# A graph layer with mixer and experts on one core: open edges of a chunk carried into the next chunk's sort, 440 gathers in place of 512

## The chip, the cores and the metric

The kernel runs on one core of one Trainium2 chip. The metric is the device time of one execution in microseconds (us), the median of several runs. The times of before are the median of 3 runs.

## The reference

```python
xn = _layernorm(x)                                    # 3125 x 256
# graph part: 53125 edges (src = row, dst = column)
support = xn @ weight
msgs = support[dst] * edge_weight[:, None]
gnn = segment_sum(msgs, src, 3125) + b
# mixer: linear attention with 8 heads over all rows, then a small MLP
q, k, v = split(xn @ Wqkv.T);  q, k = elu(q) + 1, elu(k) + 1
t = (q @ (k.T @ v)) / (q @ sum(k) + 1e-6)
x1 = layer_norm(t + xn, g1, b1)
mix = layer_norm(gelu(x1 @ W1.T + b1) @ W2.T + b2 + x1, g2, b2)
x = x + gnn + mix
# experts: top 2 of 16, hidden 512, on layernorm(x), then a layer norm
x = x + ffn(_layernorm(x))
```

## The kernel before

**Tiles.** The 3125 rows of x are 25 tiles of 128 rows (`TT`, `NB`: a tile is a bucket too). Everything up to the experts lies in SBUF as `xa`, one slice of 256 columns for each tile.

**The edges must be sorted by bucket.** They lie in an edge table of 128 partitions and 416 columns (`EC`). The kernel gives each edge a place in a list in which the edges of a bucket fill tiles of 128, pads the last tile of each bucket, and then treats a tile of the list as one message: POOL gathers 128 rows of `support` by an indirect DMA into `g[:, k]` (L426), DVE builds a 128x128 selection `sel` from the edges' rows and weights (`select`, L876), PE multiplies the two (`message`, L1437), and DVE adds the product to the bucket's tile of `xa` (`add`, L945). The number of the bucket is read from `btab` into a register.

**Chunks.** The table is sorted in 4 chunks of 104 columns. Each chunk pads each of its 25 buckets, so it takes up to 128 tiles (`ST`), and all of them are worked through, filled or not: 4 x 128 = 512 messages. The places come from DVE in the steps `buckets`, `bucket_counts`, `bucket_starts`, `running_places` (one scan over 25 x 106 numbers of 16 bits), `own_places`, `places`, and `tile_table` fills `btab`; PE makes two small products between them. The sort itself is one product for each column: DVE makes two one-hot tables, `L` and `O` (`onehot`, L795), ACT scales `O` by weight and by edge number (`values`, L511 and L513), PE multiplies them into the bank `bsort` (`sort`, L1401). When a chunk is done, `records` copies the bank into `rec` and `reci`, from which `window` and `indices` make the input of the selections and gathers.

**Turns.** The order is written by hand, one stream for each engine, with semaphores between them. The front sorts chunk 0, makes xn and `support`, and counts chunk 1. Then PE runs the first 3 tiles (`FRONT`) of the keys, queries and values by themselves: `KQ`, `V_`, `KVQ`, with ACT's `elu_parts` and DVE's `kq_` between them. After that come 32 turns of 16 messages (`U`). Turns 0 to 23 also sort the next chunk, 13 columns each. Turns 0 to 10 ("passing turns") carry two tiles of `KQ`, `V_`, `KVQ`; DVE's `kq_` of them stands at steps 2 and 9 of the turn (`PASS1_AT`), PE's `KQ` at steps 0 and 7. Turn 11 begins with `kv_sums`. Turns 11 to 23 carry one tile of the mixer each (`start_0` to `finish_3` on DVE), turns 24 to 31 two, in halves of 8 messages (`half_step`). Step k of a turn on DVE has `select`, perhaps a one-hot, and `add(k - 2)`.

**What couples the engines.** A message on PE waits for its gather, for its selection, and on each even step until all but the last few products were added (`message_added`, at most 6 products are open while the sort runs); an add waits for its product and for the add before. A gather waits for its quarter of `idxw`, which waits until the 4 messages that used these slots a turn ago are done:

```python
def indices(turn, q, at):
    after(dve, "message_product", turn * U + (q + 1) * QU - 1 - U)
    v.tensor_copy(idxw[:, q * QU:(q + 1) * QU], reci[:, 2, ds(at * U + q * QU, QU)]).then_inc(s["indices_ready"], 1)
```

The first quarter of the indices of a new chunk can only be made after `records`, at step 9 of the last turn of a chunk. After the messages come the statistics and the router, the expert tiles, and the last norm; none of that is touched.

## Time and profile before

| | us |
|---|---|
| median of 3 runs | 1157.58 (1156.99 to 1158.98) |
| profiled execution, its own time | 1158.93 |
| its span, first to last instruction | 1156.6 |
| first gather | 123.17 |
| first message on PE | 135.47 |
| last add of a message ends | 806.9 |

Starts in a timeline count from the first instruction of the span. A row of the timeline can merge several instructions of one line (x4), and its duration is then theirs together. DVE and PE overlap the end of one instruction with the start of the next, so what an instruction costs its engine is the distance to the next start where they stand back to back, and this is a little less than its duration. The mean granted clock of TensorE over the execution was 0.938 of full speed.

### The profile page before, as it was taken

To read this page: it belongs to the slowest core of one execution; us is meant where nothing else is said; L and a number is where in the kernel's file an instruction comes from. 1 tells how busy PE (TensorE), PEld (TensorE's weight loads), DVE (VectorE), ACT (ScalarE), POOL (GpSimd) and SP (SyncE) were. 2 spreads that over 40 slices of the span, in tenths; PEclk is the share of its full clock that TensorE was granted. 3 is DMA by queue.
4 is the path that set the end of the run, shared out by engine and by line. 5 is a ranking of instruction groups with operands and counts; after the bars stand their busy time and mean duration, and the time that the engine had idled before them with its cause. 6 is when DMAs were issued, how large, how long until landed. Compare 5 with 4: busy or idle time off the path is not lost.

```text
span 1156.6 us, 20110 instructions
## 1 busy us (share of the span) xinstructions
PE 943.0 (82%) x4866; PEld 761.0 (66%) x4866; DVE 855.5 (74%) x2660; ACT 553.5 (48%) x1536; POOL 685.6 (59%) x685
## 2 busy tenths in 40 slices
PE   0898899899998788898898888878259999999910
PEld 0586677676676566676676566657139999999900
DVE  8968478878778999798897788877924555455567
ACT  0886655455554565566564354442613333333323
POOL 0000567777577777777777777774025655655546
PEclk9999999999999999899999899999559999999965
DMA  6032334344434343544446665535536777777563
GB/s 223 28 117 71 97 105 119 93 115 115 89 114 124 98 121 112 121 116 148 143 133 145 173 183 172 174 105 93 169 105 187 208 208 214 215 211 202 183 243 103
DMA packets 101326, 164.69 MB, mean 142 GB/s; under 512 B 17251, under 2 KB 69581, under 8 KB 101122
## 3 DMA queue, kind: packets, MB, share of 16 engines
q0 software_dynamic: 30720, 83.99, 27.8%
q1 hardware_dynamic: 70530, 79.81, 21.0%
q8 instruction: 32, 0.52, 0.2%
q14 instruction: 44, 0.36, 0.1%
HBM read 139.03 MB, written 24.72 MB: 142 GB/s over the span
## 4 chain that ended last, share of the span: by engine, by line
PE 44%; DVE 18%; issue 13%; POOL 10%; DMA 9%; DVEq 3%; ACT 2%; SPq 0%; POOLq 0%; ACTq 0%
PE bank L1603 10%; POOL g L426 10%; PE bank L1611 9%; DMA g<-support,idxw 7%; PE bank L1401 7%; PE bank L1437 7%; DVE xa L945 3%; PE bank L1377 2%; DVE sel L876 2%; PE bank L1371 2%; PE bank L1594 1%; DVE O L795 1%; PE bank L1586 1%; DVE nmr L1310 1%; PE bank L1458 1%
## 5 line engine op out<-in xcount | busy, mean ns | idle before, releaser
L426 POOL DMA_INDIRECT g<-support,idxw x512 | 509.5, 995 | 287.5 <-DVE idxw L873 148.2
L1437 PE MATMUL bank<-g,sel 128*128 128x256 f32 x1024 | 315.7, 403 | 77.5 <-DMA g<-support,idxw 58.2
L1437 PEld LDWEIGHTS bank<-g,sel 128*128 128x128 f32 x1024 | 181.5, 195 | 153.0 <-DMA g<-support,idxw 101.3
L1401 PE MATMUL bank<-OV,L 128*128 128x256 f32 x832 | 240.8, 391 | 17.1 <-ACT OV L513 13.8
L945 DVE TENSOR_TENSOR xa<-xa,bank 128x256 f32 x512 | 211.4, 413 | 48.0 <-PE bank L1437 35.8
L1401 PEld LDWEIGHTS bank<-OV,L 128*128 128x128 f32 x832 | 158.7, 194 | 48.2 <-ACT OV L513 23.1
L876 DVE TENSOR_SCALAR sel<-cs,win 128x128 f32<-128x128 f32 x512 | 176.7, 361 | 7.8 <-issue 6.8
L511 ACT ACTIVATE OV<-O,wt 128x128 f32<-128x128 f32 x416 | 159.8, 390 | 31.5 <-DVE O L795 31.4
L513 ACT ACTIVATE OV<-O,eid 128x128 f32<-128x128 f32 x384 | 149.4, 389 | 0.0
L644 ACT ACTIVATE hT<-bank,b1s 128x128 f32<-128x128 f32 x256 | 73.2, 368 | 147.9 <-PE bank L1603 147.9
L1603 PEld LDWEIGHTS bank<-x2T,w1c 128*128 128x128 f32 x1024 | 126.5, 195 | 3.2
L1603 PE MATMUL bank<-x2T,w1c 128*128 128x128 f32 x1024 | 126.8, 278 | 0.0
L1611 PE MATMUL bank<-w2s,hT 128*128 128x256 f32 x512 | 120.9, 379 | 0.0
L440 POOL DMA_INDIRECT y_rows<-yo,si x64 | 63.5, 992 | 91.0 <-DVE gi L1244 55.3
L1259 DVE SCALAR_TENSOR_TENSOR yo<-bank,ws,zo 128x256 f32<-128x256 f32 x64 | 30.9, 483 | 100.4 <-PE bank L1611 100.4
L435 POOL DMA_INDIRECT gx<-xn,gi x64 | 62.9, 983 | 68.0 <-DVE gi L1244 52.3
L1611 PEld LDWEIGHTS bank<-w2s,hT 128*128 128x128 f32 x512 | 92.4, 190 | 9.9
L795 DVE TENSOR_TENSOR L<-bank,lohi 128x512 f32<-128x512 f32 (+1 forms) x96 | 69.8, 727 | 5.9 <-PE bank L1401 5.1
L795 DVE TENSOR_TENSOR O<-bank,lohi 128x512 f32<-128x512 f32 (+1 forms) x96 | 69.4, 723 | 0.0
L565 ACT ACTIVATE x1T<-bank,colsb 128x128 f32<-128x128 f32 x25 | 11.4, 458 | 92.0 <-PE bank L1449 92.0
L1264 DVE COPY w1c<-w1s 128x1024 f32 x64 | 44.2, 693 | 13.3 <-PE bank L1603 12.7
L557 ACT ACT_TABLE_LOAD x26 | 33.4, 1283 | 35.2 <-DVE sm L913 35.1
(246 smaller groups left out, 1225.4 us busy)
## 6 DMA issues: line engine op xcount, KB each, us to landing
w2s<-in_w SPq DMA_DIRECT2D x64, 512.0 KB, 4.1
g<-support,idxw POOLq DMA_INDIRECT x512, 2.9
w1s<-in_w SPq DMA_DIRECT2D x16, 512.0 KB, 4.7
mr<-mixrec SPq DMA_DIRECT2D x25, 256.0 KB, 2.9
w1s<-y_rows SPq DMA_DIRECT2D x4, 1024.0 KB, 10.2
mixrec<-qT SPq DMA_DIRECT2D x25, 128.0 KB
xn<-u SPq DMA_DIRECT2D x5, 640.0 KB, 3.8
mixrec<-xr SPq DMA_DIRECT2D x12, 256.0 KB, 2.2
```

Source lines behind the costliest of these rows:

```text
L426: pool.indirect_dma_start(out=g[:, j, :], out_offset=None, in_=support[:, :], in_offset=bass.IndirectOffsetOnAxis(ap=idxw[:, j:j + 1], axi ...
L440: pool.indirect_dma_start(out=y_d[:, :], out_offset=bass.IndirectOffsetOnAxis(ap=si[:, k:k + 1], axis=0), in_=yo[:, k, :], in_offset=None) ...
L511: last = A(OV[:, j, 0, :], O[:, b, r, :], ACT.Copy, scale=wt[:, ds(turn * SORT + j, 1)])
L513: last = A(OV[:, j, 1, :], O[:, b, r, :], ACT.Copy, scale=eid[:, ds(turn * SORT + j, 1)])
L644: last = A(hT[:, k % 2, c, :], B[1 + k % 2][:, c * P:(c + 1) * P], ACT.Relu, bias=b1s[:, ds(e * 4 + c, 1)])
L795: last = TTo(dst_, biota[:, 0:P].unsqueeze(1).broadcast_to([P, n, P]), lohi[:, tab, ds(turn * SORT + j0, n)].unsqueeze(2).broadcast_to([P, ...
L876: TS(sel[:, k, :], iota, win[:, 1, k:k + 1], win[:, 0, k:k + 1], ALU.is_equal, ALU.mult).then_inc(s["selections"], 1)
L945: TTo(xt(b), xt(b), region(turn, k), ALU.add).then_inc(s["message_added"], 1)
L1401: mm(bsort[:, 0:2 * P], L[:, j, :], OV[:, j, :, :].rearrange("p a b -> p (a b)"), start=False, stop=False, skip_group_check=True).then_inc ...
L1437: mm(region(turn, k), sel[:, k, :], g[:, k, :], start=True, stop=True).then_inc(s["message_product"], 1)
L1603: last = mm(B[1 + k % 2][:, f * P:(f + 1) * P], w1c[:, k % 2, c * F + f * P:c * F + (f + 1) * P], x2T[:, k % 2, c * P:(c + 1) * P], start= ...
L1611: last = mm(B[5 + k % 2][:, 0:D], hT[:, k % 2, c, :], w2s[:, k, c, :], start=(c == 0), stop=(c == 3))
```

## The change

The chunks become (104, 64, 64, 64, 64, 56) columns. Of a chunk only whole tiles go into the list. The tile that a bucket leaves open is carried: its edges are put at their places in the next chunk's sort by one more product (`carried`), and the next chunk's counts start from them (`car`). The sorted bank is therefore copied (`raw_copy`) and multiplied twice: by `into_list`, which picks the whole tiles (`list_product`), and by `into_next`. The list is one list for all chunks, of fixed length `MSG` = 440: 27 turns of 16 and a last one of 8. A chunk's part of it starts at a place that is read from `gtab` into a register (`list_start`). Sorted are 16 columns a turn, in one-hots of 4 columns, in turns 0 to 19; each chunk takes 4 turns (`SPAN`). `FRONT` is 5 in place of 3 tiles, so that the passing turns are 0 to 9; turns 10 to 15 carry one mixer tile, turns 16 to 27 two. A chunk's steps are written at fixed places of its 4 turns.

```diff
-NCH = 4
-CC = EC // NCH
-ST = (CC * P + NB * (P - 1)) // P
+CHUNKS = (104, 64, 64, 64, 64, 56)
+NCH = len(CHUNKS)
+CO = tuple(sum(CHUNKS[:c]) for c in range(NCH + 1))
+CC = CHUNKS[0]
+SHORT = 3
+EL = EC - (EC * P - NE) // SHORT
+LIST = CO[NCH - 1] + P
-SORT = CC // (ST // U)
-BATCH = ((0, 5), (5, 9), (9, 13))
+MSG = -(-((NE + NB * (P - 1)) // P) // HU) * HU
+TURNS, LASTU = divmod(MSG, U)
+SORT = 16
+BW = 4
+FB = CC // BW
+SPAN = 4
+SORT_TURNS = -(-(EC - CC) // SORT)
+HALF_TURN = 16
-FRONT = 3
+FRONT = 5
...
             def bucket_starts(c):
                 after(dve, "counts_product", c)
                 total, beyond = bcount[c][:, c_total:c_total + NB], bcount[c][:, c_beyond:c_beyond + NB]
-                TS(pad[:, :], total, float(P - 1), None, ALU.add)
-                dve.drain()
-                v.tensor_copy(nbi[:, :], pad[:, :])
+                ends = c == NCH - 1
+                Mv = view(M, c)
+                if c == 0:
+                    v.tensor_copy(xs[:, :], total)
+                else:
+                    TTo(xs[:, :], total, car[:, :], ALU.add)
+                dve.drain()
+                TS(nbi[:, :], xs[:, :], float(P - 1) if ends else 0.0, None, ALU.add)
                 dve.drain()
                 TS(nbi[:, :], nbi[:, :], 7, 7, ALU.arith_shift_right, ALU.arith_shift_left)
                 dve.drain()
-                v.tensor_copy(pad[:, :], nbi[:, :])
+                if ends:
+                    v.tensor_copy(pad[:, :], nbi[:, :])
+                else:
+                    v.tensor_copy(whole[:, :], nbi[:, :])
+                    dve.drain()
+                    TTo(car[:, :], xs[:, :], whole[:, :], ALU.subtract)
+                    dve.drain()
+                    TS(opn[:, :], car[:, :], kc[:, 8:9], 0.0, ALU.is_gt, ALU.add, accum_out=kc[:, 3:4])
+                    dve.drain()
+                    STT(pad[:, :], opn[:, :], float(P), whole[:, :], ALU.mult, ALU.add)
                 dve.drain()
                 v.tensor_tensor_scan(endb[:, 0:NB], pad[:, :], pad[:, :], 0.0, ALU.add, ALU.bypass)
-                TTo(upto[:, :], total, pad[:, :], ALU.subtract)
+                TTo(upto[:, :], xs[:, :], pad[:, :], ALU.subtract)
                 dve.drain()
                 TTo(upto[:, :], beyond, upto[:, :], ALU.add)
-                TS(pad[:, :], endb[:, 0:NB], cs[:, C_SLOT:C_SLOT + 1], 0.0, ALU.is_le, ALU.add, accum_out=endb[:, 31:32])
...
+                if not ends:
+                    STT(list_at[:, c:c + 1], open_[:, c:c + 1], -FAR, kc[:, 7:8], ALU.mult, ALU.add)
+                    v.tensor_copy(gtab[0:1, c + 1:c + 2], kc[0:1, 10:11])
+                if c > 0:
+                    STT(next_at[:, c - 1:c], open_[:, c - 1:c], FAR, kc[:, 9:10], ALU.mult, ALU.add)
+                dve.drain()
+                last = TS(dcol[:, c % 2, :], iota, list_at[:, c:c + 1], tile_b[:, c:c + 1], ALU.is_equal, ALU.mult)
...
-            def onehot(turn, b):
-                j0, j1 = BATCH[b]
-                n = j1 - j0
-                after(dve, "sort_product", turn * SORT + j1 - 1 - SORT)
-                for tab, dst_ in ((0, L[:, j0:j1, :]), (1, O[:, b, 0:n, :])):
-                    last = TTo(dst_, biota[:, 0:P].unsqueeze(1).broadcast_to([P, n, P]),
-                               lohi[:, tab, ds(turn * SORT + j0, n)].unsqueeze(2).broadcast_to([P, n, P]), ALU.is_equal)
+            def onehot(i):
+                a, j = i * BW, i * BW % SORT
+                after(dve, "sort_product", a + BW - 1 - SORT)
+                for tab, dst_ in ((1, L[:, j:j + BW, :]), (0, O[:, j:j + BW, :])):
+                    last = TTo(dst_, biota[:, 0:P].unsqueeze(1).broadcast_to([P, BW, P]),
+                               lohi[:, tab, a:a + BW].unsqueeze(2).broadcast_to([P, BW, P]), ALU.is_equal)
...
+            def raw_copy(c):
+                after(dve, "chunk_sorted", c)
+                TS(into_list[:, :], iota, list_at[:, c:c + 1], None, ALU.is_equal)
+                if c < NCH - 1:
+                    TS(into_next[:, :], iota, next_at[:, c:c + 1], None, ALU.is_equal)
+                v.tensor_copy(rawT[:, :], bsort[:, 0:2 * P])
+                dve.drain()
+                dve.sem_inc(s["raw_copied"], 1)
+
             def records(c):
-                after(dve, "chunk_sorted", c)
-                v.tensor_copy(reci[:, 0, :], bsort[:, P:2 * P])
-                v.tensor_copy(rec[:, 0, :], bsort[:, 0:P])
-                dve.drain()
+                at = 0 if c == 0 else list_start(c)
+                after(dve, "list_sorted", c)
+                v.tensor_copy(reci[:, 0, :], bsort[:, 3 * P:4 * P])
+                v.tensor_copy(rec[:, 0, ds(at, P)], bsort[:, 2 * P:3 * P])
+                dve.drain()
+                dve.sem_inc(s["records_ready"], 1)
                 TS(reci[:, 1, :], reci[:, 0, :], P - 1, None, ALU.bitwise_and)
-                TS(reci[:, 2, :], reci[:, 0, :], 7, None, ALU.arith_shift_right)
-                dve.drain()
-                v.tensor_copy(rec[:, 1, :], reci[:, 1, :]).then_inc(s["records_ready"], 1)
-                dve.drain()
...
+            def counting(turn):
+                span, at = divmod(turn, SPAN)
+                c, passing = span + 2, turn < KV_TURN
+                if c >= NCH:
+                    return ()
+                plan = {0: ((7, buckets), (9, bucket_counts)),
+                        1: ((2, bucket_starts), (11, running_places)) if passing else ((7, bucket_starts), (14, running_places)),
+                        2: ((2, tile_table), (5, own_places), (12, places)) if turn <= KV_TURN else ((3, own_places), (7, tile_table), (12, places))}
+                return tuple((k, lambda f=f: f(c)) for k, f in plan.get(at, ()))
+
+            def sorted_records(turn):
+                c, at = divmod(turn, SPAN)
+                if at != 0 or not 0 < c < NCH:
+                    return ()
+                return (0, lambda: raw_copy(c)), (4, lambda: records(c))
...
+            def list_product(c):
+                after(pe, "raw_copied", c)
+                for k in range(2):
+                    last = mm(bsort[:, (2 + k) * P:(3 + k) * P], rawT[:, k * P:(k + 1) * P], into_list[:, :], start=True, stop=True)
+                last.then_inc(s["list_sorted"], 1)
+
+            def carried(c):
+                mm(bsort[:, 0:2 * P], into_next[:, :], rawT[:, :], start=False, stop=False, skip_group_check=True)
...
-                        for j in range(SORT):
-                            if k == (j * HU // SORT if closes else j):
-                                sort(sort_turn, j)
+                    if begins and k == 2:
+                        list_product(c)
+                    if begins and k == 5:
+                        after(pe, "records_ready", c)
+                        if c < NCH - 1:
+                            sort_open()
+                            carried(c)
+                    for j in range(n):
+                        if k == (6 + j * 10 // SORT if begins else j):
+                            sort(CC + turn * SORT + j)
+                    if n and (turn == SORT_TURNS - 1 or at == SPAN - 1) and k == n - 1:
+                        sort_close()
```

**DVE, the bucket starts of a chunk in a passing turn.** Before, these twelve rows and a last one on `M` stand between two selections (`pad`, `nbi`, `upto`, `endb` are tables of 25 numbers):

```order
L714 TENSOR_SCALAR pad<-bank 128x25
L716 CAST nbi<-pad 128x25
L718 TENSOR_SCALAR nbi<-nbi 128x25
L720 CAST pad<-nbi 128x25
L722 SCALAR_TENSOR_TENSOR endb<-pad 128x25
L723 TENSOR_TENSOR upto<-bank,pad 128x25
L725 TENSOR_TENSOR upto<-bank,upto 128x25
L726 TENSOR_SCALAR pad,endb<-endb,cs 128x25
L729 TENSOR_TENSOR upto<-upto,endb 128x25
L730 TENSOR_SCALAR endb<-endb 128x1
L732 TENSOR_TENSOR M<-upto,nb_ 128x25
L733 TENSOR_SCALAR dcol<-cs,endb 128x128
```

Now 32 rows stand in the same place (step 2 of the second turn of a chunk); these are the first twelve, the rest ends with the two `dcol`:

```order
L771 TENSOR_TENSOR xs<-bank,car 128x25
L773 TENSOR_SCALAR nbi<-xs 128x25
L775 TENSOR_SCALAR nbi<-nbi 128x25
L780 CAST whole<-nbi 128x25
L782 TENSOR_TENSOR car<-xs,whole 128x25
L784 TENSOR_SCALAR opn,kc<-car,kc 128x25
L786 SCALAR_TENSOR_TENSOR pad<-opn,whole 128x25
L788 SCALAR_TENSOR_TENSOR endb<-pad 128x25
L789 TENSOR_TENSOR upto<-xs,pad 128x25
L791 TENSOR_TENSOR upto<-bank,upto 128x25
L792 TENSOR_SCALAR dump,endb<-endb,cs 128x25
L794 TENSOR_TENSOR dump<-endb,pad 128x25
```

The starts have grown from 13 instructions to 31 or 32, most of them with a `drain` between.

**DVE, the start of turn 4 (a chunk is sorted).** Before, `records` stands at step 9 of a chunk's last turn (turns 7, 15 and 23), with the window and the first indices of the next chunk behind it:

```order
L859 CAST reci<-bank 128x128
L860 COPY rec<-bank 128x128
L862 TENSOR_SCALAR reci<-reci 128x128
L863 TENSOR_SCALAR reci<-reci 128x128
L865 CAST rec<-reci 128x128
L869 COPY win<-rec 128x32
L873 COPY idxw<-reci 128x4 x2
```

Now, at step 0 of turns 4, 8, 12, 16 and 20:

```order
L962 TENSOR_SCALAR into_list<-cs,list_at 128x128
L964 TENSOR_SCALAR into_next<-cs,next_at 128x128
L965 COPY rawT<-bank 128x256
L990 TENSOR_SCALAR sel<-cs,win 128x128
L905 TENSOR_TENSOR L<-bank,lohi 128x512
L905 TENSOR_TENSOR O<-bank,lohi 128x512
L990 TENSOR_SCALAR sel<-cs,win 128x128
L1080 TENSOR_LOAD btab
L898 SCALAR_TENSOR_TENSOR kq<-Er,Rr 128x512
```

and at step 4 of the same turn the records, with the place in the list in a register:

```order
L874 TENSOR_LOAD gtab
L972 CAST reci<-bank 128x128
L973 ISA
L973 COPY rec<-bank 128x128
L976 TENSOR_SCALAR reci<-reci 128x128
L977 REGISTER_ALU
L977 TENSOR_SCALAR rdst<-reci 128x128
L979 ISA
L979 COPY rec<-reci 128x128
```

The copy and its two pickers are new, and the records stand four steps into a turn whose gathers don't need them.

**PE, from the end of the front to the first message.** Before, three tiles stand between the closing product of the sort (L1404) and the first message (L1437); the last of them:

```order
L1377 MATMUL bank<-wAs,xT 128x512 x2
L1383 MATMUL bank<-wAs,xT 128x256 x2
L1391 MATMUL bank<-vs,kq 128x129 x2
L1393 MATMUL bank<-cs,kq 128x128 x2
L1397 MATMUL bank<-zeros 128x256
L1437 MATMUL bank<-g,sel 128x256
L1401 MATMUL bank<-OV,L 128x256
```

Now five tiles stand there, and before them `list_product` behind the closing product; the beginning:

```order
L1526 MATMUL bank<-zeros 128x256
L1519 MATMUL bank<-into_list,rawT 128x128 x2
L1548 MATMUL bank<-zeros 128x256 x2
L1489 MATMUL bank<-wAs,xT 128x512 x2
L1495 MATMUL bank<-wAs,xT 128x256 x2
L1503 MATMUL bank<-vs,kq 128x129 x2
L1505 MATMUL bank<-cs,kq 128x128 x2
```

Two tiles have moved from the turns to the time before the first message, and `list_product` waits there for DVE's copy.

## Rows read from the trace of the kernel before

**Rows 1.** The page, part 4: the chain that ended last, by engine.

```profile
PE 44%; DVE 18%; issue 13%; POOL 10%; DMA 9%; DVEq 3%; ACT 2%; SPq 0%; POOLq 0%; ACTq 0%
```

**Rows 2.** Timeline of POOL: first gathers of turns 0, 11 and 24, and the last.

```profile
123.17 1.14 POOL L426 DMA_INDIRECT g<-support,idxw  x1 [121.18 <-DVE idxw L873]
...
366.19 0.95 POOL L426 DMA_INDIRECT g<-support,idxw  x1 [0.30 <-issue]
...
634.69 1.02 POOL L426 DMA_INDIRECT g<-support,idxw  x1 [0.30 <-issue]
...
798.06 0.94 POOL L426 DMA_INDIRECT g<-support,idxw  x1 [0.30 <-issue]
```

**Rows 3.** The page, part 5: the gathers (busy us, mean ns, idle before).

```profile
L426 POOL DMA_INDIRECT g<-support,idxw x512 | 509.5, 995 | 287.5 <-DVE idxw L873 148.2
```

**Rows 4.** Windows, turns 16 to 23 and 24 to 31: us, then busy of PE, PEld, DVE, ACT, POOL.

```profile
473.30:634.70 161.40, 142.38 (x658) 110.12 (x658) 136.12 (x449) 97.03 (x264) 122.36 (x129) 0.98 0.48 136
634.70:805.00 170.30, 140.55 (x689) 102.56 (x688) 135.05 (x509) 69.85 (x115) 125.61 (x128) 0.94 0.56 150
```

**Rows 5.** The chain in order of time, 57 to 120 us: start, us, what.

```profile
57.28 2.16 PE bank L1401 x10
...
90.27 6.08 DVEq L743
```

**Rows 6.** Timeline of PE: the second FRONT tile, and the first message.

```profile
125.94 1.88 PE L1377 MATMUL bank<-wAs,xT 128*128 128x512 f32 x4
...
135.47 0.59 PE L1437 MATMUL bank<-g,sel 128*128 128x256 f32 x2
```

**Rows 7.** Timeline of DVE, a passing turn (turn 5) from kq to kq.

```profile
236.51 0.69 DVE L787 SCALAR_TENSOR_TENSOR kq<-Er,Rr 128x512 f32<-128x512 f32 x1 [2.52 <-ACT Rr L494]
...
241.91 1.51 DVE L744 TENSOR_TENSOR S<-S,M 128x2600 int16<-128x2600 int16 x1
...
244.31 0.68 DVE L795 TENSOR_TENSOR L<-bank,lohi 128x512 f32<-128x512 f32 x1
...
256.46 0.69 DVE L787 SCALAR_TENSOR_TENSOR kq<-Er,Rr 128x512 f32<-128x512 f32 x1 [2.22 <-ACT Rr L494]
```

**Rows 8.** Timeline of DVE, 9 to 27 us: the steps of chunk 0.

```profile
9.06 1.51 DVE L703 TENSOR_TENSOR M<-key,number 128x2600 int16<-128x2600 int16 x1
10.64 2.86 DVE L707 TENSOR_REDUCE nb_<-M 128x25 f32<-128x2600 int16 x1
...
14.09 0.18 DVE L714 TENSOR_SCALAR pad<-bank 128x25 f32<-128x25 f32 x1 [0.32 <-PE bank L1343]
14.35 0.18 DVE L716 CAST nbi<-pad 128x25 int32<-128x25 f32 x1
...
17.01 5.68 DVE L740 TENSOR_TENSOR_SCAN S<-M 128x2650 int16<-128x2650 int16 x1
...
24.36 2.10 DVE L752 TENSOR_TENSOR S<-S 128x1248 int16<-128x1248 int16 x4
```

**Rows 9.** Timeline of DVE and POOL, 217 to 225 us: a scan and a gather.

```profile
217.73 5.68 DVE L740 TENSOR_TENSOR_SCAN S<-M 128x2650 int16<-128x2650 int16 x1
...
218.17 5.99 POOL L426 DMA_INDIRECT g<-support,idxw  x1 [0.30 <-issue]
```

**Rows 10.** Timeline of DVE, 301 us: the records of chunk 1.

```profile
301.11 0.28 DVE L859 CAST reci<-bank 128x128 int32<-128x128 f32 x1
...
302.42 0.18 DVE L869 COPY win<-rec 128x32 f32<-128x32 f32 x1
```

**Rows 11.** Timeline of POOL, 303 us: the first gather of chunk 1 (turn 8).

```profile
303.46 0.94 POOL L426 DMA_INDIRECT g<-support,idxw  x1 [6.60 <-DVE idxw L873]
```

**Rows 12.** Waits of DVE in 145 to 345 us: total, times, longest.

```profile
DVE kq L787 <- ACT Rr L494: 28.9, 10, 4.5
```

**Rows 13.** Waits of PE in 145 to 345 us: total, times, longest.

```profile
PE bank L1437 <- DVE xa L945: 12.2, 9, 3.0
```

**Rows 14.** Timeline of DVE, 805 us: the last two adds of the messages.

```profile
805.92 0.98 DVE L945 TENSOR_TENSOR xa<-xa,bank 128x256 f32 x2 [2.15 <-PE bank L1437]
```

More of the change, by code:

```diff
@@ L428, in _ @@
             pool.wait_ge(s["support_stored"], 1)
-            with pool.Fori(0, NCH * (ST // U)) as turn:
+            with pool.Fori(0, TURNS) as turn:
                 for j in range(U):
                     gather(j, turn)
+            for j in range(LASTU):
+                gather(j, TURNS)
             def token_rows(m, k):
@@ L532, in _, with later @@
                 qT_copy(t)
-            for j in range(*BATCH[0]):
-                values(TL, j)
+            values(FB)
+            def later(turn, n):
+                i = FB + turn * (SORT // BW) + n
+                if i < EC // BW:
+                    values(i)
             def front_act(turn):
@@ L828, in _ @@
             tile_table(0)
[L829 to L830 removed]
+            for i in range(FB):
+                onehot(i)
                 if i < len(x_parts):
@@ L932, in _, with turn_dve @@
             regs = [dve.alloc_register(f"bucket{k}") for k in range(U)]
-            def turn_dve(turn, at, base, sort_turn, start, finish, follow, chunk=None, tiles=(), step=None, late=0):
+            def turn_dve(turn, start=None, finish=None, tiles=(), step=(), late=0):
+                count = U if turn < TURNS else LASTU
+                coming = 0 if turn == TURNS else LASTU if turn == TURNS - 1 else U
                 def add(k, mixed=False, also=None):
@@ L945, in add @@
                     TTo(xt(b), xt(b), region(turn, k), ALU.add).then_inc(s["message_added"], 1)
-                then = {"turn": at + 1, "chunk": 0, None: None}[follow]
-                for k in range(U):
+                for k in range(count):
                     if k in PASS1_AT and tiles:
                         kq_(tiles[PASS1_AT.index(k)])
-                    if step is not None:
-                        for at_, f in step:
-                            if k == at_:
-                                f()
+                    for at_, f in step:
+                        if k == at_:
+                            f()
@@ L972, in turn_dve @@
-                    if follow is not None and k == HU + 1:
-                        after(dve, "selections", turn * U + U - 1)
-                        window(then)
-                        if follow == "chunk":
-                            indices(turn + 1, 0, then)
-                        indices(turn + 1, 1, then)
-                    if follow == "turn" and k == QU + 1:
-                        indices(turn + 1, 0, then)
-                    if follow is not None and k == 3 * QU + 1:
-                        indices(turn + 1, 2, then)
@@ L982, in turn_dve @@
-                    if follow is not None and k >= HU + 2:
+                    if k == 1 and count > HU:
+                        dve.load(regs[HU:U], btab[0:1, turn * U + HU:turn * U + U])
+                    if k == HU + LAG and coming:
+                        dve.load(regs[0:HU], btab[0:1, turn * U + U:turn * U + U + HU])
+                    if k == HU + 1 and coming:
+                        after(dve, "selections", turn * U + U - 1)
+                        window(turn + 1)
+                    for q, at_ in ((0, QU + 1), (1, HU + 1), (2, 3 * QU + 1)):
+                        if k == at_ and q * QU < coming:
+                            indices(turn + 1, q)
@@ L983, in turn_dve @@
+                    if coming and k >= HU + 2:
                         if k == HU + 2:
-                            after(dve, "window_ready", turn + 1)
+                            dve.drain()
                             select(0)
@@ L1003, in turn_dve @@
                         finish_3(finish, turn * U + k - LAG)
-                add(U - 2)
-                if sort_turn is not None:
-                    onehot_ahead(sort_turn, 2)
-                add(U - 1)
-                if follow is not None:
-                    indices(turn + 1, 3, then)
+                add(count - 2)
+                add(count - 1)
+                if coming == U:
+                    indices(turn + 1, 3)
             v.memset(sm[:, 16:18], 1.0)
             for b in range(2):
-                onehot(TL, b)
+                onehot(FB + b)
+            raw_copy(0)
             records(0)
@@ L1017, in _ @@
             for q in range(4):
-                indices(0, q, 0)
-            after(dve, "window_ready", 0)
+                indices(0, q)
+            dve.drain()
             for k in range(HU):
```

434 lines of the change are left out of this document (244 added, 190 removed).

## The prediction

> **What bounds the kernel now.** I read the chain by engine first: PE has 44% of it, DVE 18%, POOL 10% and DMA 9% [rows 1]. That is a mixture of stages, so the timeline of POOL comes next. It cuts the span in three: a front up to the first gather at 123.17, the messages, and everything behind the last add, which ends at 806.9 [rows 2, 14]. The rest, 349.7 us, is not touched. The profiled execution took 1158.93 us, 2.3 more than its span and 1.35 more than the median of 1157.58; I work in the span and take the difference over to the median.
>
> The messages are POOL's. A gather keeps it 0.95 to 1.0 us, and about 0.3 us of issue lies before the next one, so it starts one every 1.25 us [rows 2, 3]: 20.0 us for a turn. From the first gather of turn 11 to that of turn 24 the 208 gathers take 268.5 us, 20.65 a turn, 5.4 of it in one stall beside a scan [rows 2]. 512 gathers are worth 640 us, and first to last take 675.
>
> **What the second engine has.** The change removes gathers but adds DVE work, so DVE's load must be priced. In turn 5 two `kq` in equal places of successive turns start 19.95 apart [rows 7]. Of this DVE idled 2.2 at the second one, and 1.7 belong to a chunk's `own_places` and table. That leaves **16.0 us** of a passing turn's own work, four below POOL. A mixer turn with its sort has 136.1/8 = **17.0**, a half-turn pair without a sort 135.05/8 = 16.9, of which some 1.0 are biases added once: **15.9** [rows 4]. So DVE has 3 to 4 us a turn of cover, and nothing that fits into it costs time.
>
> **The change, part by part.**
>
> *Fewer messages.* 72 gathers less, worth 72 x 1.25 = 90 us if POOL stays the bound.
>
> *Sixteen columns a turn instead of 13.* Two one-hots of four columns start 0.6 apart (0.68 busy, and they overlap) [rows 7], 0.3 a column: +0.9 us on DVE. Passing turn 16.9, mixer turn 17.9, and I add 0.6 for idle issue that the busy sum misses: 18.5. A half-turn pair with a sort: 15.9 + 16 x 0.3 = 20.7. On PE a product of 256 columns takes 0.43 (ten passes in 2.16) [rows 5]. A passing turn has 16 messages, 16 sorts and two tiles of about 3.3 each (`KQ` 1.73, `V_` 0.86, the rest 0.7, counted in columns at that pace): 20.4, where it had 19.1. So PE is just above POOL too.
>
> *The chunk's steps.* They occur once in 4 turns and no longer once in 8. Scaled from 104 to 64 columns, from the steps of chunk 0 [rows 8]: `buckets` 1.5 to 0.95, the reduce and counts 3.1 to 2.15, the scan 5.68 to 3.65, `own_places` 1.5 to 1.0 [rows 7], `places` 4.0 (2.1 for its additions and seven small instructions behind them) to 3.3, since the small ones hardly shrink, the table 0.6 with its register. The starts have 13 instructions in 2.92 us before [rows 8]; a drained one costs 0.26 (14.09 to 14.35). Now 31 or 32 stand there, 13 or 14 times with a drain and 18 without at about half the price, an estimate: 3.5 + 2.4 = **5.9**. `raw_copy` I take as 0.95 (two selections, one copy of 256), and `records` takes 1.3 [rows 10], plus a register load: 2.8. Together **20.4 us per chunk**, 5.1 a turn. Bounds: if the small instructions without a drain cost nothing, 18; if all cost a drained one, 23.
>
> *Sum on DVE.* In turns 0 to 9: 16.9 x 10 + 54.5 (chunk 2 without a joint 17.6, chunk 3 20.9, chunk 4 up to its scan 16.0) = 223.5. That is above POOL's 200 and PE's 204: **DVE becomes the bound**. Turns 10 to 15: 18.5 x 6 + 4.9 (rest of chunk 4) + 2.5 (`kv_sums`, sixteen small copies at 0.13 and its waits, so far covered) + 17.9 (chunk 5, 56 columns) = 136.3. Turns 16 to 19: 20.7 x 4 + 2.8 = 85.6.
>
> *Coupling.* Engines that are close to each other don't hide each other fully. Before, in ten turns, PE waited 12.2 us for adds and DVE 28.9 for `kq` [rows 12, 13]. The second wait exists since DVE catches up with PE; when DVE is late it goes. I add 1 us a turn in turns 0 to 15, and 2 in turns 16 to 19, where three engines stand near 20: DVE 20.7, PE about 20.4 (16 + 16 products, two mixer tiles of 3.3), ACT 18 (69.85/8 = 8.7 for two tiles, and 0.6 a column, which is what one tile leaves of 97.0/8) [rows 4]. At no coupling at all it is 24 us less, the low end.
>
> *The front.* `bucket_starts(0)` is longer on the path, +1.9. Chunk 1's steps are on it too, the DVE gap of 6.08 us at 90.27 in the chain [rows 5]: starts +3.0, scan -2.1. The closed sort waits for `raw_copy` and `list_product`: +1.5. Two more FRONT tiles: a tile takes 4.55 us, from 125.94 to 135.04 two, and the product at 135.47 follows [rows 6]: +9.1. It is a chain through ACT and DVE, so none of it is hidden. First message: 135.5 + 13.4 = **148.9**. The passing turn that this saves was under POOL's cover.
>
> *The chunk joint.* POOL waited 6.6 us for the first indices of chunk 1, because these need `records` [rows 11]. The list is a turn ahead, so this goes. It is inside the 675 and not a gain apart.
>
> *Gathers under DVE.* A scan of 5.68 us stretches the gather beside it from 0.95 to 5.99 [rows 9]. Four scans of 3.5 now stand in the turns where two of 5.7 stood. As long as DVE is the bound POOL has the time; were POOL the bound, it would be 12 us and not 10. The Trainium skill (SBUF — State Buffer, Who interferes with whom) says that a two-input DVE operation keeps GpSimd only from reading, and infers that writing descriptors goes on beside it. By that these gathers would not stretch; the trace says otherwise for both scans, and I go by the trace. By the page's rule the POOL-bound rival below would be 12 us faster, and my own sum the same.
>
> *The end.* At turn 20 POOL has filled its slots, some 12 gathers ahead. 108 are left at 1.275, 138 us, and the last add ends 8.8 after the last gather starts, as before [rows 2, 14]: 146.
>
> *Sum:* 148.9 + (223.5 + 10) + (136.3 + 6) + (85.6 + 8) + 146 = **764.3** against 806.9: -42.6. So the span becomes 1114, and the median **1115 us**. Of the 90 us, half comes through.
>
> **Rivals.**
>
> *POOL stays the bound* (my DVE steps are dear by half, or the slots smooth them). First gather 123.2 + 4.4 = 127.6, 440 x 1.25 = 550, a stall of 14 in turn 0 because the first message comes late, 12 for scans, 8 of small ones as before, 8.8 at the end: 720. That is -87: 1071 us. For it: DVE idles in every turn now. Against: 16.9 + 5.1 is over 20.
>
> *Joints stall again.* PE may sort on only after `records_ready` at step 5, and DVE copies only a closed bank. If each of five joints costs the 6.6 of before, it is 33 us more: 1148.
>
> *The wait at `kq` stays beside the work: slower or equal.* DVE then idles 2.5 us more in each of the 20 sorting turns, as its waits before (28.9 in ten turns) [rows 12]: +50, 1165. It decides from 2.1 us a turn. For it: PE has 20.4 and can't run ahead, and `kq` stands two steps behind `KQ` as before. Against: after the starts (5.9 us) PE has up to six products of lead, and the wait needs DVE to be the faster one.
>
> **How the numbers follow.** DVE-bound as summed, with the bounds of the steps (2.4 for each of four chunks, either way) and of the coupling (24 less, 30 more), 1078 to 1150: 0.80; the joints' 1148 are in it and get 0.05 of their own. POOL-bound, below 1078: 0.10. Coupling that eats all: 0.05. The range 1078 to 1150 leaves out 0.15. A difference below 0.2%, 2.3 us, can't be told from no change here. Faster 0.94, same 0.01, slower 0.05.
>
> **What would show it.** POOL: gathers of turns 0 to 19 with waits for `idxw`, 22 to 25 us a turn, heavier in every second turn of a chunk (starts and scan, 26), and 20.0 to 20.5 a turn from turn 20. DVE: hardly any wait at `kq` in turns 1 to 2 of a chunk, over 90% busy in turns 0 to 19. PE: first message near 149; waits for adds well above 12 us. Starts of a chunk: 5.9 us. No wait of POOL near 6 us at a joint. I am wrong if POOL starts a gather every 1.25 us through turns 0 to 15, or if turns 16 to 19 take over 25 us each.

## The result

The changed kernel takes **1155.44 us** (median of 17 runs, 1149.41 to 1158.87), the kernel before 1158.76 (17 runs). The ratio is 0.9962, 95% interval 0.9947 to 0.9977: faster by 0.4%, where I had forecast 3.7% (1115) and a range that ended at 1150. Of the 90 us that 72 gathers are worth, 3 came through.

The profiled execution has a span of 1152.6 us. **The page of the changed kernel**, the chain by engine and the groups that answer to [rows 1, 3]:

```profile
PE 53%; DVE 24%; issue 9%; ACT 5%; DMA 4%; DVEq 4%; POOL 2%; SPq 0%; POOLq 0%; ACTq 0%
...
L461 POOL DMA_INDIRECT g<-support,idxw x440 | 443.7, 1008 | 348.9 <-DVE idxw L987 235.7
L1559 PE MATMUL bank<-g,sel 128*128 128x256 f32 x880 | 270.9, 403 | 67.4 <-DVE xa L1060 49.0
```

POOL has left the chain (10% to 2%), and its wait for indices has grown from 148.2 to 235.7 us: 87.5 us, nearly the whole of what it was spared. So POOL was relieved and then made to wait. The questions are which engine makes it wait, and why for so long.

**The time by stage**, from the timelines of POOL and of DVE: the first gathers of turns 0 and 4 and the last one, and the last two adds, which answer to [rows 2, 14].

```profile
126.71 1.14 POOL L461 DMA_INDIRECT g<-support,idxw  x1 [124.72 <-DVE idxw L987]
...
236.99 0.95 POOL L461 DMA_INDIRECT g<-support,idxw  x1 [0.30 <-issue]
...
793.61 0.95 POOL L461 DMA_INDIRECT g<-support,idxw  x1 [0.30 <-issue]
```

```profile
802.78 0.98 DVE L1060 TENSOR_TENSOR xa<-xa,bank 128x256 f32 x2 [2.23 <-PE bank L1559]
```

The last add ends 3.1 us sooner than before. **Windows of the changed kernel**, cut at the first add of turns 0, 10, 16 and 20 (us; busy of PE, PEld, DVE, ACT, POOL; granted clock; DMA share; GB/s), which answer to [rows 4]:

```profile
153.50:412.30 258.80, 226.87 (x960) 178.93 (x959) 210.41 (x647) 128.66 (x407) 164.11 (x158) 0.93 0.31 92
...
412.30:551.30 139.00, 113.03 (x523) 91.14 (x521) 125.12 (x407) 83.44 (x238) 93.86 (x94) 0.96 0.34 101
551.30:652.90 101.60, 91.29 (x429) 73.82 (x430) 76.26 (x278) 66.03 (x157) 60.45 (x64) 0.92 0.44 140
652.90:803.90 151.00, 126.56 (x650) 93.95 (x651) 124.71 (x467) 64.93 (x107) 108.68 (x109) 0.95 0.54 145
```

| stretch | forecast | measured | difference |
|---|---|---|---|
| to the first message on PE | 148.9 | 148.75 | -0.1 |
| turns 0 to 9 | 233.5 | 258.8 | **+25.3** |
| turns 10 to 15 | 142.3 | 139.0 | -3.3 |
| turns 16 to 19 | 93.6 | 101.6 | **+8.0** |
| first message to first add, and the end | 146 | 4.8 + 151.0 | +9.8 |

The row to look at is the first window. I had called DVE the bound there, over 90% busy. It is busy 210.4 of 258.8 us, 81%, and PE 226.9, 88%, part of it at a lower clock. No engine is full, so no sum over one engine can give this stretch. Turns 10 to 15, where DVE has 125.1 of 139.0, came out near their sum.

**The waits of DVE and PE, 145 to 345 us**, which answer to [rows 12, 13] (total, times, longest). The first names ACT's `Rr`, which ACT makes out of PE's `KQ`:

```profile
DVE kq L898 <- ACT Rr L531: 36.5, 15, 3.9
```

```profile
PE bank L1559 <- DVE xa L1060: 22.4, 9, 4.0
```

Both waits have grown (from 28.9 and 12.2), where I had said that the first would go. Taken over turns 0 to 9 of each kernel (140.7 to 356.5 us before, 153.5 to 412.3 now), DVE's wait at `kq` goes from 28.9 to 33.9, and PE's wait for adds from 12.2 to 30.3: the second has grown most. They take turns. **PE and DVE around the starts of chunk 3 (turn 5)**: PE stops at the seventh message, because its six open products have not been added, and then runs on slowly.

```profile
275.80 0.69 DVE L898 SCALAR_TENSOR_TENSOR kq<-Er,Rr 128x512 f32<-128x512 f32 x1 [0.52 <-ACT Rr L531]
276.41 0.18 DVE L771 TENSOR_TENSOR xs<-bank,car 128x25 f32<-128x25 f32 x1
...
282.42 0.35 DVE L990 TENSOR_SCALAR sel<-cs,win 128x128 f32<-128x128 f32 x1
```

```profile
283.87 0.67 PE L1559 MATMUL bank<-g,sel 128*128 128x256 f32 x2 [4.04 <-DVE xa L1060]
284.38 0.92 PE L1514 MATMUL bank<-OV,L 128*128 128x256 f32 x2
285.09 1.06 PE L1559 MATMUL bank<-g,sel 128*128 128x256 f32 x2
285.95 1.06 PE L1514 MATMUL bank<-OV,L 128*128 128x256 f32 x2
```

The block of starts lasts 6.0 us (276.41 to 282.42; 5.9 forecast), and PE runs on for 3.4 us of it (to 279.80) before it stops. A product of 256 columns is one row of two passes (x2). Behind the stop such products start 0.86 us apart, and 0.43 apart further on. **Windows of the same place** say why: the first line is the stop, the second what follows it, the third what follows the stop behind the scan in the same turn.

```profile
279.80:283.87 4.07, 0.03 (x1) 0.03 (x1) 3.64 (x25) 1.05 (x4) 1.96 (x3) 1.00 0.33 103
283.87:288.00 4.13, 4.13 (x10) 2.98 (x11) 4.13 (x13) 0.00 (x0) 0.95 (x1) 0.59 0.00 0
...
299.31:305.00 5.69, 5.69 (x18) 4.88 (x19) 4.94 (x17) 0.38 (x1) 4.17 (x6) 0.50 0.36 105
```

The granted clock is 0.59 and 0.50 of full speed behind the stops, so PE goes at the lower of its two levels (1.2 GHz) for some microseconds. DVE meanwhile works off its six adds, catches up, and stands before the second `kq` of the turn, which needs PE's `KQ` of message 7. **DVE in the same turn:**

```profile
292.20 0.69 DVE L898 SCALAR_TENSOR_TENSOR kq<-Er,Rr 128x512 f32<-128x512 f32 x1 [3.33 <-ACT Rr L531]
...
295.26 3.60 DVE L841 TENSOR_TENSOR_SCAN S<-M 128x1650 int16<-128x1650 int16 x1
```

So in one turn PE waits 4.04 us for DVE, DVE 3.33 us for PE, and then, behind the scan, PE 3.36 us for DVE again.

The rest of what I had named in the profile: no 6.6 us wait of POOL at a joint [rows 11], as forecast (a turn that begins a chunk starts with the usual 0.30, at 236.99 above); gathers of turns 1 to 9 22.3 to 28.1 us a turn (22 to 26 forecast), and of turns 20 to 26 20.2 to 21.3 (20.0 to 20.5 forecast); the scan takes 3.60 and stretches the gather beside it to 4.19 (5.68 and 5.99 before, [rows 9]).

### The profile page after: what moved, and what is told of

The parts are those of the page before. It is cut to its first block, busy times and chain, and to the rows that moved or that the text cites. A ratio compares the mean times of both kernels' runs of the same rounds, so it can differ in the third digit from the quotient of the medians.

```text
span 1152.6 us, 19349 instructions
## 1 busy us (share of the span) xinstructions
PE 924.7 (80%) x4772; PEld 758.9 (66%) x4772; DVE 837.4 (73%) x2709; ACT 553.3 (48%) x1536; POOL 620.2 (54%) x613
## 3 DMA queue, kind: packets, MB, share of 16 engines
q1 hardware_dynamic: 70530, 79.81, 20.9%
## 4 chain that ended last, share of the span: by engine, by line
PE 53%; DVE 24%; issue 9%; ACT 5%; DMA 4%; DVEq 4%; POOL 2%; SPq 0%; POOLq 0%; ACTq 0%
PE bank L1740 10%; PE bank L1748 9%; PE bank L1514 9%; PE bank L1559 8%; DVE xa L1060 4%; PE bank L1489 4%; DVE sel L990 3%; DMA g<-support,idxw 2%; PE bank L1483 2%; POOL g L461 1%; DVE O L905 1%; PE bank L1731 1%; PE bank L1503 1%; PE bank L1723 1%; DVE nmr L1422 1%
## 5 line engine op out<-in xcount | busy, mean ns | idle before, releaser
L461 POOL DMA_INDIRECT g<-support,idxw x440 | 443.7, 1008 | 348.9 <-DVE idxw L987 235.7
L1559 PE MATMUL bank<-g,sel 128*128 128x256 f32 x880 | 270.9, 403 | 67.4 <-DVE xa L1060 49.0
L1559 PEld LDWEIGHTS bank<-g,sel 128*128 128x128 f32 x880 | 162.3, 200 | 113.5 <-issue 70.4
L1060 DVE TENSOR_TENSOR xa<-xa,bank 128x256 f32 x440 | 180.4, 410 | 25.3 <-PE bank L1559 17.4
L1514 PEld LDWEIGHTS bank<-OV,L 128*128 128x128 f32 x832 | 164.4, 200 | 48.7 <-ACT OV L550 17.7
L990 DVE TENSOR_SCALAR sel<-cs,win 128x128 f32<-128x128 f32 x440 | 149.5, 355 | 9.2 <-issue 7.3
L905 DVE TENSOR_TENSOR L<-bank,lohi 128x512 f32<-128x512 f32 x104 | 70.6, 679 | 4.4 <-PE bank L1514 3.5
L905 DVE TENSOR_TENSOR O<-bank,lohi 128x512 f32<-128x512 f32 x104 | 70.4, 677 | 0.0
L898 DVE SCALAR_TENSOR_TENSOR kq<-Er,Rr 128x512 f32<-128x512 f32 x25 | 17.3, 691 | 53.2 <-ACT Rr L531 53.2
L541 ACT ACTIVATE qT<-bank 128x256 f32<-128x256 f32 x25 | 9.6, 384 | 93.6 <-PE bank L1505 93.6
```

The lines of the kernel that those rows point to most:

```text
L461: pool.indirect_dma_start(out=g[:, j, :], out_offset=None, in_=support[:, :], in_offset=bass.IndirectOffsetOnAxis(ap=idxw[:, j:j + 1], axi ...
L905: last = TTo(dst_, biota[:, 0:P].unsqueeze(1).broadcast_to([P, BW, P]), lohi[:, tab, a:a + BW].unsqueeze(2).broadcast_to([P, BW, P]), ALU. ...
L990: TS(sel[:, k, :], iota, win[:, 1, k:k + 1], win[:, 0, k:k + 1], ALU.is_equal, ALU.mult).then_inc(s["selections"], 1)
L1060: TTo(xt(b), xt(b), region(turn, k), ALU.add).then_inc(s["message_added"], 1)
L1514: mm(bsort[:, 0:2 * P], L[:, j, :], OV[:, j, :, :].rearrange("p a b -> p (a b)"), start=False, stop=False, skip_group_check=True).then_inc ...
L1559: mm(region(turn, k), sel[:, k, :], g[:, k, :], start=True, stop=True).then_inc(s["message_product"], 1)
```

## The experiments

The theory on record was "DVE's sum is the bound, plus 1 us a turn of coupling". Its rivals were now three: **blocks** (starts and scan longer than PE's lead, so PE stops, and has no slack to catch up), **the wait at `kq`** (my third rival, given 0.05), and **the clock** behind each stop. For turns 16 to 19 there was a fourth, **ACT's order**. Every ratio is to the kernel before on the same chip; the changed kernel stands at 0.9962. The differences in us are between medians, and not all of these are of one chip; by the ratios they come out up to 3 us apart from them (53.8 below would be 51.9, and 4.2 would be 7.0), which changes no reading.

### One block cut in pieces

`start_pieces` is `bucket_starts` as a generator with a `yield` at each cut.

```diff
+                pieces = start_pieces(c) if at == 1 else None
+                starts = tuple((k, lambda c: next(pieces, None)) for k in ((2, 3, 4, 5, 6) if passing else (7, 8, 9, 10, 11)))
...
-                        1: ((2, bucket_starts), (11, running_places)) if passing else ((7, bucket_starts), (14, running_places)),
+                        1: starts + (((11, running_places),) if passing else ((14, running_places),)),
```

> The same instructions as the changed kernel; only `bucket_starts` of chunks 1 to 5 (6.0 us in one piece in the changed kernel's trace) is cut into five pieces that stand at five successive messages. DVE's sum is unchanged, so if that sum is the bound (my prediction's theory) the time stays at 1155 within 3 us. If what costs is the block, which is longer than the lead of six products that PE has (PE waits 4.04 us for adds behind it, then works at half clock), then PE loses about 4 + 2.5 us less in each of five chunks: 1125 to 1135.

Measured 1147.96 us, 0.9903 (0.9876 to 0.9929): 7.5 less than the changed kernel. Against the theory of the sum, but only a quarter to a third of what blocks were to give (20 to 30). From the first add of turn 4 to that of turn 5, ahead of which the starts of chunk 3 stood, it now takes 24.4 us and not 29.4. The turn with the scan stayed as long or took up to 1.3 us more, so a part was lost again.

### All steps spread over four turns

```diff
-                        1: ((2, bucket_starts), (11, running_places)) ...
-                        2: ((2, tile_table), (5, own_places), (12, places)) ...
+                        1: starts,
+                        2: ((2, tile_table), (5, running_places), (12, own_places)) ...
+                        3: ((3, places),)}
```

> As e1_split_starts, and besides each step of a chunk is moved so that the scan, `own_places` and `places` of a chunk no longer stand in turns that have another step: the scan (3.65 us) at message 5 of the chunk's third turn, `own_places` at 12, `places` at message 3 of the fourth. DVE's sum again unchanged: 1155 by the theory of the sum. By the theory of blocks the second stop of PE (3.36 us at the scan) stays or shrinks, and the load is even over four turns: 1115 to 1130.

Measured 1126.8 us, 0.9732 (0.9701 to 0.9763): 28.6 less with the same DVE instructions. **Window of turns 0 to 9 of this kernel**, first add to first add:

```profile
153.66:383.30 229.64, 213.10 (x955) 167.77 (x953) 206.10 (x646) 128.54 (x406) 158.77 (x157) 1.00 0.35 102
```

They take 229.6 us in place of 258.8, and DVE is busy for 206.1 of them. DVE's sum was not the bound in the changed kernel.

### PE kept busy through the stops

```diff
+                    if turn < KV_TURN and at == 1 and k in (6, 14):
+                        for _ in range(8 if k == 6 else 7):
+                            mm(bsort[:, 0:2 * P], zeros[:, 0:P], zeros[:, 0:2 * P], start=False, stop=False, skip_group_check=True)
                     message(turn, k)
```

> The changed kernel with eight products of zeros of 256 columns on PE ahead of message 6 and seven ahead of message 14 in the second turn of each chunk of turns 0 to 9 (added to a bank as zeros), so that PE has work through the two stops beside `bucket_starts` and the scan. The trace of the changed kernel shows records of 0.43 us in place of 0.22 behind these stops, for some 2.5 us each. If that clock is what costs: 5 to 6 stops x 2.5 = 10 to 15 us less, 1140 to 1145. If DVE's sum or its blocks cost, with PE's clock only a consequence: 1155, within 3.

Measured 1145.74 us, 0.9887 (0.9857 to 0.9917): 9.7 less, by adding work to PE. **Timeline of PE at the same place as above** (the eight products of zeros are 16 passes; the row begins behind the first of them):

```profile
276.70 3.40 PE L1623 MATMUL bank<-zeros 128*128 128x256 f32 x15
...
280.99 0.67 PE L1559 MATMUL bank<-g,sel 128*128 128x256 f32 x2 [0.89 <-DVE xa L1060]
281.49 0.59 PE L1514 MATMUL bank<-OV,L 128*128 128x256 f32 x2
281.93 0.59 PE L1559 MATMUL bank<-g,sel 128*128 128x256 f32 x2
```

**Turn 5, first add to first add**, of the changed kernel and then of this one:

```profile
282.70:309.80 27.10, 22.57 (x82) 17.58 (x83) 20.30 (x51) 8.90 (x28) 16.67 (x14) 0.81 0.26 78
```

```profile
279.80:302.40 22.60, 21.38 (x98) 16.99 (x97) 20.38 (x51) 8.85 (x28) 14.82 (x12) 1.00 0.27 81
```

The message behind the block runs at full pace, the granted clock of the turn is 1.00 and not 0.81, and the turn takes 4.5 us less. The zeros stand in turns 1, 5 and 9. From first add to first add these take 3.1, 4.5 and 3.1 us less, and no other of the turns 0 to 9 changes by more than 0.3. DVE's blocks are the same, so the slow clock behind the stops is a cost of its own. PE's total wait for adds in 145 to 345 falls from 22.4 to 9.8 us.

### `kq` two messages later

```diff
-KQ_AT, PASS1_AT, V_AT, KV_AT = (0, 7), (2, 9), (3, 10), (8, 14)
+KQ_AT, PASS1_AT, V_AT, KV_AT = (0, 7), (4, 11), (3, 10), (8, 14)
```

> The changed kernel with the first pass of a passing tile, which on DVE begins with the wait for `kq`, at messages 4 and 11 and no longer at 2 and 9. In turns 5 to 8 DVE waits 14.4 us for `kq` in seven waits. If the wait is lost time for DVE, which then is the bound, the nine or ten passing turns give back 2 to 3 us each: 1130 to 1140. If DVE would only wait later for something else, or PE is what holds the turn: 1155 within 3.

Measured 1129.49 us, 0.9749 (0.9721 to 0.9777): 26.0 less, with two numbers. **Window of turns 0 to 9 of this kernel, and DVE's waits in 145 to 345**:

```profile
154.20:386.00 231.80, 214.66 (x966) 172.72 (x965) 210.00 (x647) 129.91 (x410) 160.77 (x157) 0.99 0.35 102
```

```profile
DVE xa L1060 <- PE bank L1559: 9.9, 8, 3.1
DVE kq L898 <- ACT Rr L531: 3.9, 1, 3.9
```

231.8 us, where I had forecast 233.5 for the changed kernel. DVE is busy for the same 210 us as in the changed kernel. The 27 us between the two are idle time: in 145 to 345 the wait at `kq` fell by 32.6 us, and 9.9 came as waits for products instead. The granted clock is 0.99 and not 0.93, and PE's wait for adds in turns 0 to 9 falls from 30.3 to 15.9 us. So the wait feeds the stops. I take it that DVE, held at `kq`, goes into its next block later, and PE has used up more of its lead by then; the numbers show the two fall together, not this order of events. PE is busy for 214.7 of the 231.8 us, more than DVE.

### ACT's order in turns 16 to 19

```diff
-                later(turn, n + 1)
-                half_norm(h)
+                half_norm(h, lambda: later(turn, n + 1))   # root, norm, then the values, then x1T
                 later(turn, n + 2)
                 half_gelu(h)
```

`later` is ACT's `values` of four columns, and `half_norm` has the root, the normalisation and `x1T` of a mixer tile.

> The changed kernel with another order on ACT in the half-turns of turns 16 and later: root and normalisation of the mixer first, then four columns of `values`, then `x1T`, four more columns, gelu. In the changed kernel eight `values` instructions (2.4 us) stand between gelu and the root, and DVE waits 19.6 us in six waits for that root in turns 16 to 19, the longest 5.6. If this order is what makes turns 16 to 18 take 25 to 29 us, they give back 10 to 15 us: 1141 to 1146. By my prediction's theory (three engines close to 20 us a turn) nothing moves: 1155 within 3.

Measured 1143.5 us, 0.9854 (0.9824 to 0.9883): 11.9 less. **DVE's wait for the root in turns 16 to 19**, of the changed kernel and then of this one, and the **window of these turns** in this one:

```profile
DVE sm L1031 <- ACT sm L596: 21.2, 7, 5.3
```

```profile
DVE sm L1032 <- ACT sm L596: 7.5, 5, 2.2
```

```profile
551.70:639.10 87.40, 82.83 (x429) 67.79 (x429) 76.16 (x278) 66.06 (x157) 59.67 (x63) 1.00 0.50 161
```

87.4 us in place of 101.6, at a granted clock of 1.00 in place of 0.92. DVE and ACT do the same work in both (76.2 and 66.0 us). DVE stood before the root's reciprocal with adds queued behind it, since eight `values` lay ahead of the root on ACT. The two dear turns of the changed kernel, 17 and 18, took 29.0 and 28.8 us at a granted clock of 0.88 and 0.83; here they take 23.2 and 22.0 at 1.00. How the 14.2 us divide between the wait and the clock isn't shown.

### The three together

> The starts in five pieces and the scan in a turn of its own (e2_spread, -29 us against the changed kernel), `kq` at messages 4 and 11 (e4_pass1_later, -26) and ACT's order of e5_act_order. In the turns 0 to 9 the first two both work on the same lost time: DVE's sum of 223.5 us for them is the floor, which e4 has nearly reached with 230. So these two together give 30 to 35, and the order 10 to 15 more: 1105 to 1115. If they add up in full, 1090 to 1095.

Measured 1101.67 us, 0.9514 (0.9480 to 0.9549): 53.8 less than the changed kernel, and below the 1105 to 1115 expected. **Turns 5 to 8 of this kernel**:

```profile
260.20:347.70 87.50, 85.12 (x384) 67.47 (x383) 81.73 (x250) 51.08 (x162) 65.38 (x64) 1.00 0.36 107
```

A passing turn takes 21.9 us, and PE is busy for 21.3 of them: now PE is the bound, with DVE at 20.4. I had PE at 20.4. **Turns 0 to 9 of this kernel**:

```profile
152.00:371.90 219.90, 214.61 (x970) 170.44 (x968) 205.64 (x645) 129.91 (x410) 160.00 (x157) 1.00 0.36 107
```

ACT's order bears on later turns, so this stretch shows the other two edits alone: 38.9 us less than the changed kernel, where spreading gave 29.2 and `kq` later 27.0. They overlap by 17 us. The stretch is also 3.6 us shorter than the 223.5 that I had as DVE's sum and floor.

### DVE work added ahead of `kq`, in two kernels

```diff
                     if k in PASS1_AT and tiles:
+                        for i in range(4):
+                            if i % 2 == 0:
+                                dve.drain()
+                            TS(scratch[:, i % 2, :], cs[:, 0:P], 1.0, None, ALU.mult)
                         kq_(tiles[PASS1_AT.index(k)])
```

The two kernels are the changed one and the one with `kq` later. (The first expectation sets 28.9 us of one stretch of the kernel before beside 53 us of the whole changed kernel. Over the whole kernels it is 42.7 us in 14 waits and 53.2 in 21.)

> The changed kernel with four small DVE instructions and two drains, on a tile that nobody reads, ahead of every `kq` of turns 0 to 9: some 1.2 to 1.5 us at 20 places, 24 to 30 us of DVE work in all. If DVE's sum is the bound, the time grows by all of it: 1180 to 1185. If DVE waits at that place for `kq` anyway (28.9 us in 21 waits before, 53 now), the added work lies within the wait: 1155 to 1163.

> e4_pass1_later (1129.5) with the same 24 to 30 us of added DVE work ahead of every `kq`, which now stands at messages 4 and 11, where DVE hardly waits. There DVE's sum should be the bound, if the wait is what hid it: 1150 to 1160, so all or nearly all of the added work is paid. If the time stays under 1140, DVE isn't the bound there either.

Measured 1167.3 us for the first, 1.0058 (1.0029 to 1.0088), and 1151.14 for the second, 0.9927 (0.9901 to 0.9954). **Turns 0 to 9 of the first and of the second**:

```profile
154.50:417.00 262.50, 226.97 (x959) 178.58 (x958) 224.74 (x722) 128.44 (x405) 162.35 (x158) 0.93 0.30 90
```

```profile
152.30:406.90 254.60, 224.94 (x960) 177.36 (x959) 226.92 (x726) 129.89 (x410) 161.39 (x158) 0.95 0.31 93
```

DVE's busy time grows by 14 and 17 us. The stretch grows by 3.7 us where `kq` stands at 2 and 9 (258.8 to 262.5), and by 22.8 where it stands at 4 and 11 (231.8 to 254.6). In the changed kernel DVE had most of this time to spare at that very place (its wait at `kq` in 145 to 345 falls from 36.5 to 22.8 us). One edit later it has not, and all of the added work is paid. The stretch grows there by 6 us more than DVE's busy time; PE's wait for adds grows from 15.9 to 26.5 and the granted clock falls from 0.99 to 0.95, so this is not DVE's sum alone either. The median of the first rose by 11.9, more than its stretch; between 4 and 8 of that are outside turns 0 to 9. In the profiled execution 2.9 of it lie in turns 16 to 19, and I don't know why.

### The kernel before, with `kq` later

The edit of the fourth experiment, in the kernel before.

> The kernel before the change, with `kq` at messages 4 and 11 in place of 2 and 9, nothing else. There DVE also waits for `kq` (28.9 us in ten turns) but POOL holds the turn, so the wait should cost nothing: 1158 within 2. If it moves down by more than 5 us, the wait cost time before the change as well, and what e4 gained isn't owed to the change.

Measured 1149.58 us, 0.9903 (0.9883 to 0.9924): 10.4 less. A miss: I took POOL for the only bound before. Turns 0 to 9 took 215.8 us there (first adds), not 200, and take 208.6 now. [Rows 2] had it: from the first gather of turn 0 to that of turn 11 are 243.0 us, 22.1 a turn, and I had read only the stretch behind. Most of the gain lies at a chunk joint. **POOL, the first gather of turn 8 in this kernel**, where the kernel before waits 6.60 us [rows 11]:

```profile
295.12 1.48 POOL L426 DMA_INDIRECT g<-support,idxw  x1 [0.30 <-issue]
```

The gathers of turn 7 take 20.1 us in place of 26.5. The changed kernel has no such joint. So the wait at `kq` did cost time before the change, some 10 us, but how much of the 26 us of the changed kernel was lost there before isn't shown.

### Three FRONT tiles in place of five

The edit is made in the kernel with the three together.

```diff
-HALF_TURN = 16
+HALF_TURN = 15
-FRONT = 5
+FRONT = 3
+                if c == NCH - 1:
+                    plan[2], plan[3] = ((3, running_places), (7, tile_table), (11, own_places), (14, places)), ()
```

> e6_combined with three FRONT tiles in place of five, eleven passing turns in place of ten, half-turns from turn 15, and the places of the last chunk at message 14 of the turn before, since the next is a half-turn. My prediction put the two tiles at +9.1 us of front, and the passing turn that they save at nothing. e6 has passing turns of 21.7 and mixer turns of 22.8 us, so the tiles should come back in full: first message 9 us earlier, 1090 to 1095. If passing turns are the dearer ones by then, or the half-turn beside a sort costs over 25, 1100 and more.

Measured **1097.5 us**, 0.9454 (0.9430 to 0.9478), the fastest here, 4.2 less than the three together. **The first message** comes at 140.53 and not at 148.67, 8.1 sooner (9.1 forecast for the two tiles):

```profile
140.53 0.59 PE L1575 MATMUL bank<-g,sel 128*128 128x256 f32 x2
```

**Turn 14**, where all steps of the last chunk now stand together, gives half of it back: it takes 27.1 us (23.1 in the three together), in which PE is busy for 20.3.

```profile
453.90:481.00 27.10, 20.29 (x93) 15.99 (x92) 24.62 (x73) 14.97 (x47) 19.43 (x18) 1.00 0.34 98
```

## Why the prediction was wrong

**Right.** The front (148.9 against 148.75), with +9.1 for two tiles (8.1 when they were taken out). The starts, 5.9 against 6.0. The joint that no longer stalls. Turns 10 to 15 within 3.3 us. That POOL's gain of 90 would be cut by others. Turns 0 to 9 take 231.8 us in the kernel in which DVE doesn't wait at `kq`, and I had 233.5, but that is luck in good part: PE is the busier engine there, and the three together take 219.9 with the same DVE instructions, so DVE's sum of 223.5 was at least 3.6 too long.

**The step that failed** is the coupling in turns 0 to 9, "I add 1 us a turn". It was 35 us where I had 10 (258.8 - 223.5). I wrote "The second wait exists since DVE catches up with PE; when DVE is late it goes." It went from 28.9 to 36.5 us in 145 to 345. What I missed is that DVE is late in one part of a turn and early in another. Behind a block of 6 us PE stops for 4 us, and then has half the clock. By then DVE has caught up, and stands at `kq` for PE's `KQ`. What one engine loses the other does not use, since both have 20 to 21 us of work for a turn: a cycle costs the longest engine of each piece, not the longest sum. Removing `kq`'s wait gave back 26 us, spreading the blocks 28.6, PE's clock 9.7. The first two overlap (38.9 together in turns 0 to 9, 56.2 if added): they are links of one loop. My third rival had the wait at `kq`, at a chance of 0.05, with 1165, though not the blocks and the clock; the kernel came out at 1155.4, nearer to it than to my forecast. The argument that I held against it ("PE has up to six products of lead") is the one that fell: six products are less than the block.

The range was also drawn too narrow for its own terms. I named 2.4 for each of four chunks and 30 of coupling above the sum, 39.6 together, which ends at 1155, and I ended the range at 1150.

**Turns 16 to 19** were 101.6 against 93.6 (85.6 plus 8 of coupling), 25.4 a turn: over the 25 that I had named as a sign of being wrong. The cause is ACT's order of `values` and root, which the sum of ACT (18 us a turn) didn't show. With the order mended they take 87.4, near my bare sum.

**PE** was 21.3 for a passing turn and not 20.4, mis-sized by 0.9. In the combined kernel that makes PE the bound; with `kq` later alone PE is already busy for 214.7 us of ten turns, where I had 204.

**The end** was 9.8 us longer. 4.8 lie between the first message on PE and the first add, which no term held. 3.0 are gathers at 20.9 us a turn in place of 20.4 (140.7 from the first add of turn 20 to the last gather, 137.7 forecast), and 1.4 lie between the last gather and the end of the adds, 10.2 in place of 8.8. The rest is rounding: 137.7 and 8.8 are 146.5, and the forecast has 146.

**The gathers beside a scan.** The Trainium skill (SBUF — State Buffer, Who interferes with whom) infers that descriptor writing goes on beside a two-input DVE operation. The traces of both kernels have gathers that were held. **POOL beside a scan of 16-bit numbers (DVE, 295.26, 3.60 us)**:

```profile
295.42 4.19 POOL L461 DMA_INDIRECT g<-support,idxw  x1 [0.30 <-issue]
299.91 0.95 POOL L461 DMA_INDIRECT g<-support,idxw  x1 [0.30 <-issue]
```

The gather ends 0.75 us behind the scan. A gather also reads its indices from `idxw` in SBUF, so whether the reading or the writing was held isn't shown. I take it that this cost nothing, since POOL had slack (busy for 164 of the 258.8 us); no run tests it.

## What to carry to other kernels

When a change takes the slack of one engine away, and two others then lie within a few per cent of each other, don't add a flat coupling to the longest sum. Look for the pieces of work that are longer than the lead between the two, and for each wait that the late engine makes for the other, and price them one by one: here two changed numbers were worth 26 us, where 72 fewer gathers had brought 3.3. Idle time in front of a wait that seems to cost nothing beside a slower engine can fall due when that engine is relieved, and here it cost some 10 us even before.

## What the runs showed of the hardware

TensorE's granted clock fell behind stops of 3.4 and 4.0 us: 0.50 in 5.7 us and 0.59 in 4.1 us, with the engine full in both windows, that is at or near the lower level of 1.2 GHz; products of two passes started 0.86 us apart in place of 0.43. With products of zeros ahead of the stops the same turn ran at 1.00 and was 4.5 us shorter. The Trainium skill (TensorE: Matmul & The Clock Gate, Part 1) calls the slow clock the default, which activity lifts. The runs agree: with the products of zeros ahead, the clock of the turn was 1.00. In the whole of turns 0 to 9 the clock was 0.93, and 0.99 with `kq` later.
